# Self-attention weights applied on diagonal 32x32 tiles, and another order at the entry of a one-core layer kernel

## The chip, the cores and the metric

The kernel runs on one core of a Trainium2 chip. The metric is the device time of one execution in microseconds (us). The kernel before took 1345.84 us, the median of three runs that lie between 1345.80 and 1345.89. The profiled execution took 1344.86 us, of which 1343.0 us lie between its first and its last instruction (its span). All times in the rows count from the start of the span.

## The reference

There are 128 sequences of 32 rows with 256 features, and for each sequence a context of 257 rows. Three blocks follow one another, each added to its input: cross-attention from the rows to the context, self-attention among the 32 rows of a sequence, and a layer of eight experts with a limit of 160 rows each. There are 16 heads of 16 features. What the change touches is the last step of self-attention:

```python
scores = jnp.einsum('bhqd,bhkd->bhqk', q, k) * scale
weights = jax.nn.sigmoid(scores)
weights = weights / (jnp.sum(weights, axis=-1, keepdims=True) + EPS_RENORM)
attn = jnp.einsum('bhqk,bhkd->bhqd', weights, v)
attn = attn.transpose(0, 2, 1, 3).reshape(B, L, D)
return attn @ o_w.T + o_b
```

So for every sequence and head a 32x32 matrix of sigmoid weights is applied to 32 value rows of 16 features, and each result is divided by the sum of its 32 weights. Everything is float32.

## The kernel before

The 4096 rows are taken as 32 tiles of 128, that is, of four sequences (`B, L, D = 128, 32, 256`, `TB = 4` sequences in a tile, `H, HD = 16, 16`, `C = 2` halves of the features). The program of each engine is written out by hand, and the engines meet only at semaphores. The order of an engine's instructions is the order of its code: each waits for the one ahead of it, whatever it is for.

The loop `tiles` makes 34 turns, i = 0 to 33. A turn works on three tiles at once: the cross-attention of tile i, the first part of self-attention of tile i-1 (t1: queries, keys, values of the rows) and the rest of tile i-2 (t2: sigmoid weights, output, the choice of the expert). In each turn every engine goes through four batches j = 0 to 3, one per sequence of tile i. Within a batch PE does scores, keys and values of the next batch, the transposes of the probabilities and the weighted values, and in four places between them it does something for t1 or t2. The table `between` says what: the pair (j, place). Turns 32 and 33 have no batches and only finish the last tiles. After the loop the eight experts run one after another.

The scores of a batch are the matmuls of L428, its keys L401 and values L411, the transposes L444, the weighted values L459. DVE takes the maxima of the scores (L963), ACT the exponentials (L739), DVE scales them (L970, L974) and copies one half of the transposes (L980), ACT the other (L770). Keys and values need the context in a high and a low part: ACT copies the high part (`context_hi`, L755) and POOL subtracts it (`context_lo`, L1273).

The PSUM buffer `shared`, one bank, holds in turn whatever t1 and t2 need. `turn(name, count)` makes PE wait until the previous user of `shared` has been read, and notes the next reader. `spare` is a free quarter of `score`.

For self-attention of t2, PE computes the scores L515 in batch 0, in the layout keys of a sequence by heads and queries. ACT and DVE turn them into sigmoid weights `th` (L781 to L790, L1051), again keys by heads and queries. The weights are then laid out as block-diagonal 128x128 matrices, one per head, in `wbd`, which was cleared once: ACT copies the blocks of sequences 0, 1 and 2 (`sigmoid_blocks`, L799) and DVE that of sequence 3 (`sigmoid_block`, L1057). PE multiplies `wbd` by ones (`weight_sums`, L523) and by the values (`weighted_values2`, L532), in each case for two heads at a time on a 32-column group. Of two heads only one belongs to a feature row, so DVE and ACT pick even and odd heads (L1062, L1064 for the sums, L720 and L1073 for the values), DVE inverts the sums (L1069, twice 128x128) and multiplies (L1079). The result `att2` stands with features on the partitions, as the output projection (L477) needs it.

At the entry, PE projects the first queries (L390), does the last context row of all sequences (`last_rows`, L372 and L376), and then the first keys and values. The buffers are cleared by DVE in the first turn of the loop (`setup`, L912 to L920).

## Time and profile before

| what | value |
| --- | --- |
| median of three runs | 1345.84 us |
| profiled execution | 1344.86 us, span 1343.0 us |
| PE busy with matmuls | 1157.5 us (86%) |
| PE weight loads | 936.5 us (70%) |
| DVE busy | 945.0 us (70%) |
| ACT busy | 872.4 us (65%) |
| POOL busy | 569.7 us (42%) |
| chain that ended last, by engine | DVE 33%, PE 31%, ACT 20%, issue 9%, POOL 6% |
| mean granted TensorE clock | 0.970 |

A busy engine is not therefore the one that sets the time. The profile also follows the chain of work that ended last, back from the end: at each instruction it asks what released it. That chain is what an edit must shorten. In the rows below, a timeline row has the start in us, the length in us, the engine, the line, the operation, out<-in, and in brackets how long the engine sat idle before it and for whom. PEld is PE's loading of weights.

### The profile page before, as it was taken

The page shows a single profiled execution, that of the slowest core. Times are in us where ns is not written, and L with a number is a line of the kernel's source. Part 1 is how long each engine was busy: PE and PEld are TensorE (multiplying, and loading weights), DVE is VectorE, ACT ScalarE, POOL GpSimd, SP SyncE. Part 2 cuts the span into 40 slices and gives each one's busy share as a digit, 9 for nine tenths or more (in the row PEclk, how much of TensorE's full clock was granted, in tenths as well). Part 3 has the DMA queues.
Part 4 walks back from the last instruction along what each step waited for, and adds up shares of the span by engine and source line. Part 5 has one row for each costly group of instructions (what it writes and reads, how often), then busy time and mean ns, then how long its engine had stood idle before and what let it go on. Part 6 is the DMA issues. An engine that isn't in the chain of part 4 may idle for free.

```text
span 1343.0 us, 37302 instructions
## 1 busy us (share of the span) xinstructions
PE 1157.5 (86%) x14033; PEld 936.5 (70%) x14033; DVE 945.0 (70%) x2523; ACT 872.4 (65%) x2443; POOL 569.7 (42%) x1045
## 2 busy tenths in 40 slices
PE   6898889888888898889888888988898888864797
PEld 5676777767767777777767767767777677742697
DVE  3667777777777777777777777877777777763121
ACT  3676767777777667767777777667677777632131
POOL 1244454455444444444454444444444554431121
PEclk9899999999999999999999999999999999975899
DMA  6414211111211111111111111111111111000474
GB/s 148 126 47 144 84 57 43 51 54 51 52 40 45 49 52 47 50 47 39 46 48 50 49 30 50 49 49 46 50 40 39 48 48 45 14 9 13 115 225 153
DMA packets 71904, 81.93 MB, mean 61 GB/s; under 512 B 16987, under 2 KB 50732, under 8 KB 71728
## 3 DMA queue, kind: packets, MB, share of 16 engines
q1 hardware_dynamic: 65280, 75.19, 19.3%
q0 software_dynamic: 3200, 3.71, 0.8%
q8 instruction: 113, 1.85, 0.6%
q10 hardware_dynamic: 3248, 0.66, 0.2%
q14 instruction: 63, 0.52, 0.1%
HBM read 64.79 MB, written 16.56 MB: 61 GB/s over the span
## 4 chain that ended last, share of the span: by engine, by line
DVE 33%; PE 31%; ACT 20%; issue 9%; POOL 6%; SPq 0%; DVEq 0%; DMA 0%; ACTq 0%; POOLq 0%
ACT prob L739 8%; ACT wbd L799 4%; PE score L444 4%; PE vps L411 4%; PE kps L401 4%; DVE prob L974 4%; ACT qz L728 3%; DVE nmx L963 3%; PE shared L477 3%; PE shared L532 3%; PE shared L523 3%; PE score L670 3%; PE score L684 3%; DVE pr L1116 3%; POOL ctx_p L1273 2%
## 5 line engine op out<-in xcount | busy, mean ns | idle before, releaser
L739 ACT ACTIVATE prob<-score,nmx 128x257 f32<-128x257 f32 x512 | 236.2, 476 | 175.8 <-DVE nmx L963 175.0
L401 PE MATMUL kps<-ctx_p,wk_p 128*128 128x256 f32 x1536 | 213.6, 289 | 0.2 <-POOL ctx_p L1273 0.2
L411 PE MATMUL vps<-wv_p,ctx_p 128*128 128x256 f32 x1536 | 212.7, 288 | 0.0
L1273 POOL TENSOR_TENSOR ctx_p<-ctxT,ctx_p 128x512 fp32r<-128x512 f32 x128 | 152.1, 1188 | 119.8 <-ACT ctx_p L755 119.8
L411 PEld LDWEIGHTS vps<-wv_p,ctx_p 128*128 128x128 f32 x1536 | 192.6, 192 | 12.4 <-issue 12.4
L401 PEld LDWEIGHTS kps<-ctx_p,wk_p 128*128 128x128 f32 x1536 | 195.4, 192 | 5.4 <-issue 2.3
L963 DVE TENSOR_REDUCE nmx<-score 128x2 f32<-128x514 f32 x256 | 163.1, 679 | 15.7 <-PE score L428 15.7
L1291 POOL TENSOR_TENSOR plast<-const,prob 128x128 f32<-128x128 f32 x128 | 64.1, 501 | 257.7 <-DVE prob L974 257.7
L974 DVE TENSOR_SCALAR prob<-prob,rsum 128x257 f32<-128x257 f32 x512 | 158.3, 352 | 9.0
L444 PE MATMUL score<-const,prob 128*128 128x128 f32 x1024 | 145.7, 280 | 7.5 <-DVE prob L974 3.5
L444 PEld LDWEIGHTS score<-const,prob 128*128 128x128 f32 x1024 | 114.1, 142 | 44.4 <-DVE prob L974 28.6
L748 ACT ACTIVATE kT<-kps,b_k 128x256 f32<-128x256 f32 x256 | 109.0, 489 | 1.9 <-PE kps L401 1.0
L739 ACT ACTIVATION_READ_ACCUMULATOR prob<-score,nmx 128x1 f32 x512 | 105.2, 205 | 0.0
L459 PE MATMUL gather<-probT,vv 128*32 128x64 f32 x4096 | 90.0, 224 | 11.4 <-DVE probT L980 7.2
L459 PEld LDWEIGHTS gather<-probT,vv 128*32 128x32 f32 x4096 | 72.8, 109 | 34.9 <-issue 21.4
L770 ACT ACTIVATE probT<-score 128x512 f32<-128x512 f32 x128 | 76.9, 601 | 25.8 <-PE score L444 21.8
L428 PE MATMUL score<-kT,qz 32*64 32x257 f32 x2048 | 88.8, 402 | 0.0
L761 ACT ACTIVATE vv<-vps 128x512 f32<-128x512 f32 x128 | 76.0, 594 | 15.9 <-PE vps L411 15.9
L970 DVE RECIPROCAL rsum<-esum 128x2 f32<-128x2 f32 x256 | 41.8, 163 | 63.2 <-ACT prob L739 54.1
L1308 POOL TENSOR_TENSOR qks<-qk,const 128x256 f32<-128x256 f32 x32 | 43.6, 1362 | 100.4 <-DVE qk L1030 100.4
L755 ACT ACTIVATE ctx_p<-ctxT 128x512 fp32r<-128x512 f32 x128 | 80.6, 630 | 0.0
L1263 POOL TENSOR_TENSOR rstd<-ve,const 128x1 f32<-128x1 f32 x64 | 51.2, 799 | 58.5 <-DVE ve L1019 41.3
(163 smaller groups left out, 2188.4 us busy)
## 6 DMA issues: line engine op xcount, KB each, us to landing
ctxT<-in_ctxT SPq DMA_DIRECT2D x128, 257.0 KB, 3.0
w<-in_w SPq DMA_DIRECT2D x16, 1024.0 KB, 9.7
xq<-in_x SPq DMA_DIRECT2D x32, 128.0 KB, 3.3
xr<-in_x SPq DMA_DIRECT2D x32, 128.0 KB, 2.5
qbd<-qkT SPq DMA_DIRECT2D x256, 16.0 KB, 1.8
out<-row SPq DMA_DIRECT2D x32, 128.0 KB, 1.9
slots<-row SPq DMA_DIRECT2D x10, 257.0 KB, 5.6
x_a<-slots SPq DMA_DIRECT2D x8, 129.0 KB, 2.1
```

The costliest lines, as they stand in the source:

```text
L401: last = mm(kps[:, c, :], wk_p[:, x, n, c * P:(c + 1) * P], ctx_p[:, g, y, n, :], start=(n, x) == (0, LO), stop=(n, y) == (C - 1, LO))
L411: last = mm(vps[:, c, :], ctx_p[:, g, x, n, c * P:(c + 1) * P], wv_p[:, y, n, :], start=(n, x) == (0, LO), stop=(n, y) == (C - 1, LO))
L428: last = mm(score[64 * e:64 * e + 64, m, 0:S], qz[rows, half, e, j, :, :].rearrange("p h q -> p (h q)"), kT[rows, b_slot(j), e, :], start= ...
L444: last = nc.tensor.transpose(score[:, 2 * c, at:at + P], prob[:, 2 * c + g, n * P:(n + 1) * P], k["ident"])
L459: last = mm(gather[32 * g:32 * g + 32, c, :, j * L:(j + 1) * L], vv[:, b_slot(j), n, c * P + 32 * g:c * P + 32 * g + 32], probT[:, c, n, 2 ...
L739: last = af(prob[:, m, :], score[:, m, 0:S], ACT.Exp, bias=nmx[:, m:m + 1], scale=1.0, accum_out=esum[:, m:m + 1])
L748: last = af(kT[:, j % 2, c, 0:SM], kps[:, c, :], ACT.Identity, bias=b_k[:, c:c + 1], scale=1.0)
L755: af(ctx_p[:, g, HI, :, :], ctxT[:, r, :, g, 0:SM], ACT.Copy).then_inc(s["ctx_hi"], 1)
L770: af(probT[:, 1, :, :].rearrange("p n x -> p (n x)"), score[:, 2, :], ACT.Copy).then_inc(s["ptb_evac"], 1)
L963: v.tensor_reduce(nmx[:, 2 * c:2 * c + 2], score[:, 2 * c:2 * c + 2, 0:S], AX.X, ALU.max, negate=True).then_inc(s["max_done"], 1)
L974: last = v.tensor_scalar(prob[:, m, :], prob[:, m, :], rsum[:, m:m + 1], None, ALU.mult)
L1273: g.tensor_tensor(ctx_p[:, g_, LO, :, :], ctxT[:, r, :, g_, 0:SM], ctx_p[:, g_, HI, :, :].bitcast(F32), ALU.subtract).then_inc(s["ctx_part ...
```

## The change

Self-attention. The values of the rows get a 17th column of ones per head (`v2a`), so that one matmul gives the weighted values and the sum of the weights. `self_values` takes the weights `th` as they are, 32 rows by 32 columns for a sequence and a head, as the stationary operand, and the 17 columns of values as the moving one; the output goes to the same 32 partitions. For 16 heads and 4 sequences these are 64 matmuls, on the four tiles on the diagonal of PE's array. The output has rows on the partitions, so the sums lie in one column per head: DVE adds the small constant and inverts 16 columns (`inverse2`) and multiplies (`weigh2`). The result is then transposed by PE (two transposes into `spare`) and copied by ACT into `att2`. `wbd`, the block copies, the sums and the picking of even and odd heads are gone.

On PE the burst stands in place (1, 2), the transposes in (2, 1):

```order
L411 MATMUL vps<-wv_p,ctx_p 128x256 x12
L523 MATMUL shared<-wbd,const 32x256 x8
L444 MATMUL score<-const,prob 128x128 x8
L532 MATMUL shared<-wbd,v 32x256 x8
L459 MATMUL gather<-probT,vv 32x2x32 x16
L428 MATMUL score<-kT,qz 64x257 x8
L492 MATMUL shared<-aqk_p,y1T_p 128x512 x6
L401 MATMUL kps<-ctx_p,wk_p 128x256 x12
L411 MATMUL vps<-wv_p,ctx_p 128x256 x12
L477 MATMUL shared<-ao,att 128x256 x2
```

These are PE's rows of before, from the values of batch 1's turn to the output projection in batch 2. Below are the same places in the change.

```order
L411 MATMUL vps<-wv_p,ctx_p 128x256 x12
L528 MATMUL shared<-v2a,th 32x17 x64
L444 MATMUL score<-const,prob 128x128 x8
L459 MATMUL gather<-probT,vv 32x2x32 x16
L428 MATMUL score<-kT,qz 64x257 x8
L492 MATMUL shared<-aqk_p,y1T_p 128x512 x6
L401 MATMUL kps<-ctx_p,wk_p 128x256 x12
L483 MATMUL score<-const,att2n 128x128 x2
L411 MATMUL vps<-wv_p,ctx_p 128x256 x12
L477 MATMUL shared<-ao,att 128x256 x2
```

The two bursts around the transposes of the probabilities became one ahead of them, and two transposes stand between keys and values of batch 2.

On ACT, from the end of batch 0 to the end of batch 1 and the picking of even heads behind it, before:

```order
L715 ACTIVATE xnT<-shared 128x256
L799 ACTIVATE wbd<-th 32x16x32 x2
L739 ACTIVATE prob,esum<-score,nmx 128x257 x4
L728 ACTIVATE qz<-shared,b_qz,const 128x4x32 x4
L799 ACTIVATE wbd<-th 32x16x32
L715 ACTIVATE y1T<-score 128x256
L748 ACTIVATE kT<-kps,b_k 128x256 x2
L775 ACTIVATE sq,msq<-y 128x256
L761 ACTIVATE vv<-vps 128x512
L755 ACTIVATE ctx_p<-ctxT 128x512
L770 ACTIVATE probT<-score 128x512
L720 ACTIVATE att<-shared,const 128x256
```

In the change the three L799 and the L720 are not there, and the rest of these rows stands in the same order:

```order
L711 ACTIVATE xnT<-shared 128x256
L735 ACTIVATE prob,esum<-score,nmx 128x257 x4
L724 ACTIVATE qz<-shared,b_qz,const 128x4x32 x4
L711 ACTIVATE y1T<-score 128x256
L744 ACTIVATE kT<-kps,b_k 128x256 x2
L771 ACTIVATE sq,msq<-y 128x256
L757 ACTIVATE vv<-vps 128x512
L751 ACTIVATE ctx_p<-ctxT 128x512
L766 ACTIVATE probT<-score 128x512
```

That is the list of a turn without self-attention of t2.

Entry. On PE the first keys come ahead of the last rows; the change's first rows are these:

```order
L383 MATMUL shared<-const,xn 128x128 x2
L390 MATMUL shared<-xnT,wq 128x128 x4
L401 MATMUL kps<-ctx_p,wk_p 128x256 x12
L372 MATMUL shared<-lastT,wk 128x128 x4
L376 MATMUL shared<-lastT,wv 128x128 x4
L411 MATMUL vps<-wv_p,ctx_p 128x256 x12
```

Before, the twelve L401 stood behind the L376. ACT splits the first half of the context right after its copy of the normalised rows, ahead of the second weight and of the queries. The four small DMAs of the query bias count on a semaphore of their own (`bq_in`), so the projection waits only for its weights. DVE clears `qbd2` as its first instruction, and the other small buffers around the first normalisation and behind the weights; the clearing of `wbd` is gone, and `setup` keeps only the weights of later blocks.

The diff, without semaphore names and the bodies of removed functions:

```diff
...
         qbd2 = sb("qbd2", [P, C, HH, P])
-        v2 = sb("v2", [P, D])
+        v2a = sb("v2a", [P, H, HD + 1])
         th, tabs, sneg = (sb(n, [P, 2 * D]) for n in ("th", "tabs", "sneg"))
-        wbd = sb("wbd", [P, H, P])
-        ssum, att2 = sb("ssum", [P, C, P]), sb("att2", [P, C, P])
+        ssum, rsum2 = sb("ssum", [P, H]), sb("rsum2", [P, H])
+        att2n, att2 = sb("att2n", [P, D]), sb("att2", [P, C, P])
...
         counts = gather[:, 0, 0, 0:E]
-        sh_pair = shared[:, :].rearrange("p (c g n) -> p c g n", c=C, g=2)
+        sh_heads = shared[:, 0:H * (HD + 1)].rearrange("p (h d) -> p h d", d=HD + 1)
...
                 sp.dma_start(b_q[32 * m:32 * m + 32, :], a["bq"][64 * m:64 * m + 64].rearrange("(e x) -> x e", e=C),
-                             allow_slow_non_contiguous=True).then_inc(s["wq_in"], 16)
+                             allow_slow_non_contiguous=True).then_inc(s["bq_in"], 16)
...
-            def weight_sums(t):
-                pe.wait_ge(s["sig_done"], TB * (t + 1))
...
-            def weighted_values2(t):
+            def self_values(t):
+                pe.wait_ge(s["sig_flat"], t + 1)
                 pe.wait_ge(s["v2_done"], t + 1)
-                for c in range(C):
-                    for g in range(4):
-                        last = mm(shared[32 * g:32 * g + 32, c * D:(c + 1) * D], v2[:, c * P + 32 * g:c * P + 32 * g + 32],
-                                  wbd[:, 8 * c + 2 * g:8 * c + 2 * g + 2, :].rearrange("p h n -> p (h n)"),
+                if once(t):
+                    pe.wait_ge(s["zeroed"], 2)
+                for h in range(H):
+                    for j in range(TB):
+                        rows = slice(32 * j, 32 * j + 32)
+                        last = mm(shared[rows, h * (HD + 1):(h + 1) * (HD + 1)], th[rows, h * L:(h + 1) * L], v2a[rows, h, :],
...
             turn("qT_done", 1)
-            pe.wait_ge(s["wq_in"], 16 * 8)
+            pe.wait_ge(s["wq_in"], 16 * 4)
             project_queries(0)
+            pe.wait_ge(s["wparts_done"], 1)
+            keys(0, 0)
...
             pe.wait_ge(s["wparts_done"], 2)
-            keys(0, 0)
...
                     (1, 1): s1 and (lambda: (spare_free(xa, i, 1), transpose_rows(y1, "y1_done", t1, "y1t_ps", spare_c))),
-                    (1, 2): s2 and (lambda: (turn("sm_step", 2 * (t2 + 1)), weight_sums(t2))),
-                    (1, 3): s2 and (lambda: (turn("ext2_step", 2 * (t2 + 1)), weighted_values2(t2))),
+                    (1, 2): s2 and (lambda: (turn("att2n_done", t2 + 1), self_values(t2))),
                     (2, 0): s1 and (lambda: (turn("qk_done", t1 + 1), project_qk(t1))),
+                    (2, 1): s2 and (lambda: (spare_free(xa, i, 2), transpose_rows(att2n, "att2n_done", t2, "at2_ps", spare_c))),
...
                 act.wait_ge(s["s2_ps"], t + 1)
-                act.wait_ge(s["sig_done"], TB * t)
+                act.wait_ge(s["pv2_ps"], t)
...
                 af(sneg[:, :], sneg[:, :], ACT.Exp, scale=float(-SCALE)).then_inc(s["sneg_exp"], 1)
-            def sigmoid_blocks(t, batches):
-                if once(t):
-                    act.wait_ge(s["zeroed"], 2)
-                act.wait_ge(s["sig_flat"], t + 1)
-                for j in batches:
-                    b = slice(32 * j, 32 * j + 32)
-                    af(wbd[b, :, b], th[b, :].rearrange("p (h q) -> p h q", h=H), ACT.Copy).then_inc(s["sig_done"], 1)
...
             copy_rows(xnT[:, :, :], sh_c, "qt_ps", 0, "xnT_done")
+            context_hi(0, 0)
...
             act.wait_ge(s["wkv_in"], 16 * 6)
-            context_hi(0, 0)
+            keys(0, 0)
...
             context_hi(0, 1)
-            keys(0, 0)
...
                         even_heads(att, gather[:, :, 0, :], "pv_done", TB * (t1 + 1), "ext_step")
-                    if j == 2 and s2:
-                        act.wait_ge(s["o2_ps"], t2)
-                        even_heads(att2, sh_pair[:, :, 0, :], "pv2_ps", t2 + 1, "ext2_step")
...
                         queries(i + 1, 1 - half)
-                    if j == 1 and s2:
-                        sigmoid_blocks(t2, (2,))
...
                         sigmoid_tanh(t2)
+                    if j == 2 and s2:
+                        act.wait_ge(s["o2_ps"], t2)
+                        copy_rows(att2[:, :, :], spare_c, "at2_ps", t2, "att2_done")
...
                         copy_rows(xnT[:, :, :], sh_c, "qt_ps", i + 1, "xnT_done")
-                    if j == 0 and s2:
-                        sigmoid_blocks(t2, (0, 1))
...
-                if j == 0:
-                    v.memset(qbd2[:], 0.0).then_inc(s["zeroed"], 1)
-                    v.memset(wbd[:], 0.0).then_inc(s["zeroed"], 1)
-                if j == 1:
-                    v.memset(seen[:, :], 0.0).then_inc(s["seen_done"], 1)
-                    v.memset(row[:, :], 0.0).then_inc(s["slots_init"], 1)
-                    v.tensor_copy(tri_bf[:, :], k["tri"]).then_inc(s["bf_consts"], 1)
-                    v.tensor_copy(ones_bf[:, :], k["ones"]).then_inc(s["bf_consts"], 1)
-                    dve.wait_ge(s["slots_init"], 1)
-                    v.tensor_copy(row[:, 2 * D + 1:ROW], k["sentinel"]).then_inc(s["slots_init"], 1)
...
                 dve.wait_ge(s["v2_ps"], t + 1)
-                v.tensor_tensor(v2[:, :], spare, r_v2[:, :], ALU.add).then_inc(s["v2_done"], 1)
+                v.tensor_tensor(v2a[:, :, 0:HD], spare.rearrange("p (h d) -> p h d", d=HD),
+                                r_v2[:, :].rearrange("p (h d) -> p h d", d=HD), ALU.add).then_inc(s["v2_done"], 1)
...
-            def sigmoid_block(t, j):
-                dve.wait_ge(s["sig_flat"], t + 1)
-                b = slice(32 * j, 32 * j + 32)
-                v.tensor_copy(wbd[b, :, b], th[b, :].rearrange("p (h q) -> p h q", h=H)).then_inc(s["sig_done"], 1)
-            def sums2(t):
...
-            def inverse2(t, c):
...
-            def extract2(t):
...
+            def inverse2(t):
+                dve.wait_ge(s["pv2_ps"], t + 1)
+                v.tensor_scalar(ssum[:, :], sh_heads[:, :, HD], 2e-8, None, ALU.add).then_inc(s["ssum_step"], 1)
+                dve.wait_ge(s["ssum_step"], 2 * t + 1)
+                v.reciprocal(rsum2[:, :], ssum[:, :]).then_inc(s["ssum_step"], 1)
...
             def weigh2(t):
-                v.tensor_tensor(att2[:, :, :], att2[:, :, :], ssum[:, :, :], ALU.mult).then_inc(s["att2_done"], 1)
+                dve.wait_ge(s["ssum_step"], 2 * t + 2)
+                dve.wait_ge(s["at2_ps"], t)
+                v.tensor_tensor(att2n[:, :].rearrange("p (h d) -> p h d", d=HD), sh_heads[:, :, 0:HD],
+                                rsum2[:, :].unsqueeze(2).to_broadcast([P, H, HD]), ALU.mult).then_inc(s["att2n_done"], 1)
...
+            v.memset(qbd2[:], 0.0).then_inc(s["zeroed"], 1)
...
             norm_x_apply(0)
-            dve.wait_ge(s["wq_in"], 16 * 8)
+            v.memset(v2a[:, :, HD:HD + 1], 1.0).then_inc(s["zeroed"], 1)
+            v.memset(seen[:, :], 0.0).then_inc(s["seen_done"], 1)
+            v.memset(row[:, :], 0.0).then_inc(s["slots_init"], 1)
+            dve.wait_ge(s["wk_in"], 16 * 4)
+            weight_lo(wk_p[:, LO], wk[:, :, :], wk_p[:, HI], 1)
+            dve.wait_ge(s["bq_in"], 16 * 4)
...
                 v.tensor_scalar(b_qz[:, :, h], b_q[:, :], k[heads], None, ALU.mult).then_inc(s["bq_done"], 1)
-            dve.wait_ge(s["wk_in"], 16 * 4)
-            weight_lo(wk_p[:, LO], wk[:, :, :], wk_p[:, HI], 1)
...
             weight_lo(wv_p[:, LO], wv[:, :, :], wv_p[:, HI], 2)
+            dve.wait_ge(s["const_in"], 16)
+            v.tensor_copy(tri_bf[:, :], k["tri"]).then_inc(s["bf_consts"], 1)
+            v.tensor_copy(ones_bf[:, :], k["ones"]).then_inc(s["bf_consts"], 1)
+            dve.wait_ge(s["slots_init"], 1)
+            v.tensor_copy(row[:, 2 * D + 1:ROW], k["sentinel"]).then_inc(s["slots_init"], 1)
...
                         norm1(t1)
-                    if j == 2 and s2:
-                        weigh2(t2)
...
                         residual1(t1)
-                    if j == 1 and s2:
-                        sigmoid_block(t2, 3)
-                        sums2(t2)
...
                     if j == 1 and s2:
-                        inverse2(t2, 0)
-                        extract2(t2)
-                        inverse2(t2, 1)
+                        inverse2(t2)
+                        weigh2(t2)
```

## Rows read from the trace of the kernel before

**Rows 1.** Windows: length, busy time of PE, PEld, DVE, ACT, POOL; clock; DMA

```profile
64.84:73.06 8.22, 6.56 (x95) 5.71 (x90) 3.88 (x10) 6.24 (x20) 3.03 (x8) 1.00 0.31 80
73.06:81.24 8.18, 7.63 (x97) 6.07 (x91) 5.72 (x12) 5.53 (x15) 4.19 (x5) 1.00 0.29 82
610.72:620.69 9.97, 8.66 (x128) 6.67 (x122) 6.76 (x16) 9.00 (x26) 7.54 (x18) 1.00 0.08 23
620.69:629.75 9.06, 8.60 (x100) 6.70 (x95) 8.25 (x19) 5.61 (x16) 4.09 (x6) 1.00 0.25 75
```

**Rows 2.** Chain of work in order of time, turn 16: start, length, what

```profile
611.56 0.63 ACT wbd L799
...
616.23 0.64 ACT wbd L799
...
617.00 1.10 PE shared L523 x16
...
618.13 0.49 DVE ssum L1062
...
621.38 0.86 DVE ssum L1069
```

**Rows 3.** Timeline of PE and of its weight loads, turn 16

```profile
607.67 1.10 PE L477 MATMUL shared<-wo,att 128*128 128x256 f32 x4 [0.25 <-DVE att L992]
608.61 1.04 PE L444 MATMUL score<-const,prob 128*128 128x128 f32 x8
...
610.09 0.70 PE L459 MATMUL gather<-probT,vv 128*32 128x64 f32 x32 [0.22 <-DVE probT L980]
610.72 0.69 PE L428 MATMUL score<-kT,qz 32*64 32x257 f32 x16
...
613.95 0.44 PE L483 MATMUL score<-const,y 128*128 128x128 f32 x2
614.14 1.67 PE L411 MATMUL vps<-wv_p,ctx_p 128*128 128x256 f32 x12
...
632.25 0.53 PEld L540 LDWEIGHTS shared<-gw,y2T 128*128 128x128 f32 x4
```

**Rows 4.** Timeline of PE in the third quarter of turn 1

```profile
78.64 1.38 PE L444 MATMUL score<-const,prob 128*128 128x128 f32 x8 [0.45 <-DVE prob L974]
```

**Rows 5.** Line L250, the context's DMAs, first 12 us: times to landing

```profile
L250 SPq DMA_DIRECT2D ctxT<-in_ctxT x4: 427/432/967, 4.4 to 8.3; - x4
...
DMA to landing us min/median/max: 3.3/4.0/4.6
```

**Rows 6.** Timeline of POOL and of weight loads, turn 16

```profile
619.99 1.18 POOL L1273 TENSOR_TENSOR ctx_p<-ctxT,ctx_p 128x512 fp32r<-128x512 f32 x1
...
622.70 0.42 PEld L401 LDWEIGHTS kps<-ctx_p,wk_p 128*128 128x128 f32 x2
```

**Rows 7.** Timeline of PE and DVE at the entry

```profile
15.03 2.07 PE L372 MATMUL shared<-lastT,wk 128*128 128x128 f32 x8 [1.65 <-ACT qz L728]
...
18.47 2.28 PE L401 MATMUL kps<-ctx_p,wk_p 128*128 128x256 f32 x12
...
22.11 0.69 PE L428 MATMUL score<-kT,qz 32*64 32x257 f32 x16
...
28.26 0.69 PE L428 MATMUL score<-kT,qz 32*64 32x257 f32 x16
...
29.90 1.76 DVE L913 MEMSET wbd<- 128x2048 f32 x1 [0.38 <-issue]
31.58 0.63 DVE L963 TENSOR_REDUCE nmx<-score 128x2 f32<-128x514 f32 x1
```

**Rows 8.** Timeline of DVE and PE in the drain, turn 33

```profile
1222.13 0.69 DVE L1051 SCALAR_TENSOR_TENSOR th<-tabs,sneg 128x512 f32<-128x512 f32 x1 [3.74 <-ACT sneg L790]
...
1224.93 1.93 PE L523 MATMUL shared<-wbd,const 128*32 128x256 f32 x16 [5.01 <-ACT wbd L799]
...
1232.56 0.77 PE L477 MATMUL shared<-ao,att 128*128 128x256 f32 x1 [2.65 <-DVE att L1079]
```

More of the change, by code:

```diff
@@ L188, in build @@
         counts = gather[:, 0, 0, 0:E]
[L189 removed]
+        sh_heads = shared[:, 0:H * (HD + 1)].rearrange("p (h d) -> p h d", d=HD + 1)
         names = """const_in wq_in wkv_in weights_in bf_consts scaled zeroed klast_done vlast_done last_ps
[L192 removed]
+            xq_in bq_in xr_in xn_stat xn_pow xn_done qt_ps xnT_done q_ps qT_done bq_done
             k_done k_evac klast_cp v_done v_evac s_done max_done exp_done rsum_done norm_done plast_done
@@ L195, in build @@
             xrb_done o1_ps x1_step x1_done x1_pow y1_done sq_done rms_step rrms_done x1b_done y1t_ps y1T_done
-            qk_ps qk_done qkc_done qks_done qks_odd rope_done v2_ps v2_done qkt_ps qkT_done qbd2_in s2_ps sig_flat sig_done
-            sm_ps sm_step ssum_done pv2_ps ext2_step att2_done o2_ps x2_step x2_done x2_pow y2_done x2_out
+            qk_ps qk_done qkc_done qks_done qks_odd rope_done v2_ps v2_done qkt_ps qkT_done qbd2_in s2_ps sig_flat
+            pv2_ps ssum_step att2n_done at2_ps att2_done o2_ps x2_step x2_done x2_pow y2_done x2_out
             y2t_ps y2T_done g_ps route_step logit_done ex_done oh_done cum_ps pos_step cum_read seen_done pos_done
```

19 lines of the change are left out of this document (removed).

## The prediction

> **What bounds the kernel now.** I read the page's chain first, then the starts of the score matmuls, then the chain of one tile in order of time, then the timelines. On the page no engine carries the chain alone: DVE has 33% of it, PE 31%, ACT 20%. So the time is a string of hand-overs, and what counts is which of them an edit takes out of the string. The string repeats once per turn of the loop. A turn has four batches, each begun by its score matmuls (L428); I call the stretch from one start to the next a quarter, j=0 to 3. The turn used below, i=16, has its second quarter (j=1) from 610.72 to 620.69 us and its third (j=2) to 629.75: 9.97 and 9.06 us [rows 1]. Turn i=1 has no self-attention of a tile two back, and its same quarters took 8.22 and 8.18 us, with the clock granted in full in all four [rows 1]. Self-attention of tile i-2 thus costs 2.63 us in these two quarters, and this is what the change works on. The turns i=2 to 31, 30 of them, have both the batches and this work.
>
> In the chain of the second quarter the reader is to see pieces of self-attention standing in line [rows 2]: ACT lays weights out block by block (two pieces of 0.63 us, one behind the other, and later one of 0.64), PE sums them (1.10), DVE evacuates the sums in two pieces of 0.49, PE weighs the values with a burst as large as the first, and DVE's reciprocal (0.86) holds up the maxima of the third quarter.
>
> **The self-attention, part by part.** Removed per turn: four block copies, 16 wide matmuls, two passes over the sums, two 128x128 reciprocals, and the even and odd extractions. Added: 64 matmuls of 32 rows, 32 weight columns and 17 moving columns; a 16-column addition and reciprocal; one 256-column product; two transposes and ACT's copy of them. Three questions set the sum.
>
> *How long the 64 matmuls take (T).* The 8 matmuls of L428 stand as x16 in the trace, so 64 are 128 records. Loading 128 weight columns takes 0.53/4 = 0.13 us [rows 3], so 32 take 0.033. The 32 records of L459, 64 columns on four column groups, take 0.70 us [rows 3]: 0.022 per record, 0.0875 per record of one group, and 17/64 of that is 0.023. If the four diagonal tiles run side by side, 128 records cost 128/4 times something between 0.033 (load hides stream) and 0.056 (one after the other): 1.06 to 1.8 us. That different row groups do run side by side is seen in L428: 16 records of 257 columns within 0.69 us [rows 3]. I take T = 1.4. A wider bound above is L459's whole rate, 128 x 0.022 = 2.8 us; with no overlap at all it is 128 x 0.033 to 0.056, 4.2 to 7.2 us.
>
> A rule of the Trainium skill speaks against the many small matmuls: "TensorEngine Tiling (Array Packing)", section Performance Considerations, charges each matmul about 60 cycles however few its columns. By it T would be 128 x 25 ns = 3.2 us, an estimate from that page at 2.4 GHz. The trace does not agree: L459 runs at 22 ns per record with 64 columns each. By the rule the two quarters below would take 19.26 us against 19.03, and no gain would be left; that outcome is in the 0.02 at the end.
>
> *The second quarter.* Two things bound it below. First, ACT: without the block copies its list in this quarter is that of turn i=1, which took 8.22 us. Second, PE: the values of the batch end at 614.14 + 1.67 = 615.81, 5.09 after the quarter began; from the first transposes of the probabilities to the next scores takes 610.72 - 608.61 = 2.11 us where nothing intervenes [rows 3]. With T between them: 5.09 + 1.4 + 2.11 = 8.6 us. Before it writes `shared`, PE has to wait until ACT has read the queries from it; ACT came to the piece behind them at 616.23 [rows 2], and without the two block copies ahead of its exponentials it is through some 0.6 us earlier, at about the time at which the values end. So 8.6 replaces 9.97: 1.37 us gone.
>
> *The third quarter.* DVE enters it without a backlog. The sums, reciprocals and product of the old kernel are gone from its line, the three new operations read 16, 16 and 256 columns and follow the copy of the second quarter's probabilities, so they lie in the time in which DVE waits for the new scores. PE, however, gets two transposes, 0.19 us by the interval from 613.95 to 614.14 of the same shape, and keeps the output projection, 608.61 - 607.67 = 0.94 us by its twin [rows 3]. Turn i=1 had neither, but waited 0.45 us for DVE where they fit [rows 4]. So 8.18 + 0.19 + 0.94 - 0.45 = 8.86 us, against 9.06: 0.20 gone. The two transposes wait for ACT's first exponentials of the batch, since `spare` lies in a bank of scores, and the values queue behind them; the row at 613.95, behind the same wait, shows no idle time. ACT's copy of the transposes lies between the keys and the values, hidden by PE's values. If that cover goes, it costs the length of the copy, below 0.6 us.
>
> Together 1.57 us per turn, 47.1 us in 30 turns. The other two quarters are unchanged and start earlier.
>
> **The entry.** The first context half is split on ACT ahead of the queries. Its DMAs are issued from 4.4 us and land 4.6 us later at the most [rows 5]; the second of the two is issued about a microsecond later, so it is there at about 10.0. With some 0.6 us for ACT's copy and 1.18 us for POOL's difference [rows 6] the keys can start at 11.8 and, at 2.28 us [rows 7], end at 14.1. The last rows come behind them, so they start at 14.1 instead of 15.03. What follows them took, up to the first scores at 22.11, 7.1 us at most [rows 7] and now has no keys in it: scores at 21.2 or earlier, 0.9 to 3.2 us gone; I take 1.2, because the second half of the context still waits behind the last rows on ACT and the last key behind that on POOL. The b_q columns no longer hold the projection, only DVE's two small products.
>
> The clearing of the buffers is the larger item. Scores of the second batch began at 28.26, but DVE's maxima only at 31.58, after two memsets, of which the second ran 29.90 to 31.66 [rows 7]. Without them the maxima can begin when the scores' burst of 0.69 us is through, at 28.95. So 2.6 us go. The memset that stays runs before the first x lands, the smaller ones wait for nothing that follows; if they were in the way, at most 1.8 us would come back.
>
> **The drain.** In turn i=33 nothing hides the chain. Sigmoid weights are ready at 1222.13 + 0.69, and the projection starts at 1232.56 [rows 8]. PE is slower there: the 16 records of L523 took 1.93 us [rows 8], not 1.10. So T is 1.4 x 1.93/1.10 = 2.5; three DVE operations of at most 0.5 each, about 1.1; transposes 0.7; copy 0.4; hand-overs 0.3. The projection starts at 1222.9 + 5.0 = 1227.9: 4.7 us gone. For turn i=32 I take the value of a repeated turn, 1.5.
>
> **Sum.** 47.1 + 1.2 + 2.6 + 4.7 + 1.5 = 57.1 us off the profiled execution's 1344.86 gives 1287.8. The median shown, 1345.84, is 0.98 above that execution (whose span is 1343.0), so 1288.7; I say 1289.
>
> **Rivals.**
> *A, POOL takes the place of the removed waits.* The keys in the third quarter need POOL's lower part of the context, which ended at 619.99 + 1.18 = 621.17 [rows 6], 10.45 us after the second quarter began. It hangs on the slot numbers and the indirect DMA before it, not on the work removed. In the new order the keys would want it at 8.6 + 2.0 = 10.6 (as far behind the scores as before, 622.70 - 620.69 [rows 6]). That fits with 0.15 us to spare; for it: no slack; against it: all its predecessors stay where they are or move forward. Half a microsecond late takes 0.5 from each turn: 1289 + 15 = 1304; one whole gives 1319.
>
> *B, the four tiles take turns.* T is 4.2 to 7.2 us. The two quarters are then 7.2 + T + 8.86 against 19.03: slower per turn by 1.2 to 4.2 us. With 4 us gained at entry and the drain's gain lost that is 1345.84 + 37 - 4 = 1379, up to 1345.84 + 127 - 4 = 1469. It decides from T = 3.3, or 26 ns per record. For it: no matmul of before writes from four row groups into one bank, as these do into `shared`; L428's row groups write separate buffers of `score`. Against it: each diagonal tile has its own 32 output partitions, and column groups with their own partitions of one bank overlap in L459.
>
> The Trainium skill has a rule that would bring it about: "TensorEngine Tiling (Array Packing)", section Restrictions and Gotchas, says that different row tiles cannot access the same bank of PSUM at one time. Whether that covers tiles with other partitions, no run here shows.
>
> *C, a fixed cost per record.* T = 2.8 at L459's whole rate. The quarters are 18.86 against 19.03, so 0.17 x 30 = 5 us plus 8 at the ends: 1333.
>
> *D, the whole of it goes.* Both quarters fall to those of turn i=1: 2.63 x 30 + 10 = 89 us, 1257. Against it, PE still has T and the transposes to do.
>
> **Chances.** The forecast 0.66, own range 1272 to 1302 (T from 1.06 to 1.8 and the entry's 0.9 to 3.2, with 0.2 us per turn for what I overlooked). A 0.15; C 0.07; B 0.05; D 0.05; that the turns are paced by something unseen and nothing comes of it, 0.02. From 1266 to 1318 lies the forecast, most of A and a part of D, 8 in 10. Faster by over 0.2%, which is about what a measurement tells from no change, holds in all but B and the last: 0.93; same 0.02; slower 0.05.
>
> **What would show it.** The 64 matmuls as one burst of 1.1 to 1.8 us behind the values; the second quarter at 8.6 us and the third at 8.9; maxima 0.8 us after their scores in the third quarter; no memset between 27 and 32 us; the projection of the last turn within 6 us of its sigmoid. It is wrong if the burst lasts over 3 us, if PE's keys wait for POOL in the third quarter, or if the first two quarters shrink and j=3 or j=0 grow by as much.

## The result, and the profile after

The changed kernel takes 1327.03 us (median of 4 runs, 1323.34 to 1330.77); the kernel before, run beside it, 1345.87 (4 runs, 1345.80 to 1346.71). The ratio is 0.9858, with a 95% interval of 0.9835 to 0.9882. So the change gains 19 us where 57 were forecast, and the time lies outside the forecast range. The profiled execution took 1326.77 us, with a span of 1324.9 against 1343.0. The four runs of the changed kernel lie within 7.5 us of each other, those of the kernel before within 1.

| stretch, us | before | after | difference | forecast |
|---|---|---|---|---|
| start to the first scores | 22.11 | 19.56 | -2.55 | -1.2 |
| turn 0 | 31.14 | 26.46 | -4.68 | -2.6 |
| turns 1 and 2 | 68.92 | 68.09 | -0.83 | -1.6 |
| turns 3 to 30 | 1028.92 | 1023.13 | -5.79 | -44.0 |
| turn 31 to the end | 191.87 | 187.63 | -4.24 | -7.8 |

The stretches around the steady turns gave 12.3 us together, of 13.2 forecast, though the entry gave more than was said and the end less. The loss is in the 28 steady turns: 0.21 us gained in each, not 1.57. The windows of the kernel after show second and third quarters, of turns 7 and 8, the second of turn 20, and then turns 3 to 30 in one. Columns are as in [rows 1], with the GB/s of all DMAs as the last:

```profile
268.21:277.81 9.60, 8.21 (x225) 7.11 (x219) 5.32 (x15) 6.70 (x22) 7.30 (x18) 1.00 0.13 43
277.81:286.26 8.45, 8.32 (x102) 7.02 (x97) 6.87 (x17) 5.71 (x16) 4.31 (x6) 1.00 0.26 80
303.98:313.97 9.99, 8.61 (x225) 7.44 (x219) 5.36 (x15) 6.70 (x22) 7.69 (x18) 0.93 0.09 28
313.97:324.60 10.63, 10.63 (x100) 8.80 (x97) 6.91 (x16) 5.70 (x16) 4.20 (x6) 0.74 0.21 64
...
744.65:753.42 8.77, 7.98 (x224) 6.96 (x218) 5.26 (x15) 6.71 (x22) 6.47 (x18) 1.00 0.08 22
...
114.12:1137.25 1023.13, 925.42 (x14506) 778.39 (x14505) 723.60 (x2045) 677.57 (x1988) 484.81 (x897) 0.97 0.18 52
```

Two things are to be seen. In most turns at full clock the second quarter is about 9.60, where 9.97 stood [rows 1] and 8.6 was forecast; the third is 8.45, where 9.06 stood and 8.86 was forecast. Such a turn takes 35.75 us, about 1.0 less than before. But in turn 8 the granted clock of the third quarter is 0.74, a mixture of 2.4 and 1.2 GHz, and the quarter takes 2.2 us more. In 15 of the 28 turns the mean clock is below 1.00; before, it was 1.00 in all of them. The next view, PE's timeline of turn 13, shows what fills the second quarter (start, length, what, count, idle time ahead):

```profile
490.86 1.68 PE L411 MATMUL vps<-wv_p,ctx_p 128*128 128x256 f32 x12
492.62 0.56 PE L528 MATMUL shared<-v2a,th 32*32 32x17 f32 x45
493.55 0.26 PE L528 MATMUL shared<-v2a,th 32*32 32x17 f32 x6 [0.36 <-issue]
494.31 0.86 PE L528 MATMUL shared<-v2a,th 32*32 32x17 f32 x77 [0.51 <-issue]
495.11 1.09 PE L444 MATMUL score<-const,prob 128*128 128x128 f32 x8
496.64 0.70 PE L459 MATMUL gather<-probT,vv 128*32 128x64 f32 x32 [0.44 <-DVE probT L953]
```

The burst of 64 matmuls (128 records, L528) starts behind the values, as forecast, and runs quickly, but it breaks off twice. From its first record to the transposes it takes 2.49 us instead of 1.4. The profile names no releaser ("issue"): it shows no semaphore that PE waits for there. POOL's timeline of the same stretch gives the hint:

```profile
492.99 1.12 POOL L1311 DMA_INDIRECT slots<-row,sloti  x1 [0.86 <-ACT y1T L711]
494.12 0.21 POOL L1230 COPY kT<-klast 128x2 f32<-128x2 f32 x1
```

The first break begins when GpSimd issues its indirect transfer of finished rows, the second ends 0.2 us after that issue is through. The breaks go with the moment of the issue and not with the place in the burst. In turn 13 it comes 0.37 us behind the burst's start, and the first break follows the 45th record. In turn 23 it comes 0.67 us behind the start (at 859.28), and the first break follows the 76th:

```profile
858.61 0.83 PE L528 MATMUL shared<-v2a,th 32*32 32x17 f32 x76
859.85 0.25 PE L528 MATMUL shared<-v2a,th 32*32 32x17 f32 x5 [0.41 <-issue]
860.60 0.62 PE L528 MATMUL shared<-v2a,th 32*32 32x17 f32 x47 [0.49 <-issue]
```

In turn 20 GpSimd issues it 0.51 us ahead of the burst; PE still has values to work on, the burst has one break in place of two, and the second quarter takes 8.77 us (the fifth row of the windows). In turn 13 no DMA packet moves from the issue to the end of the second break (492.99 to 494.31); the transfer's own packets start 1.7 us behind its issue:

```profile
DMA packets 0, 0.00 MB, mean 0 GB/s; under 512 B 0, under 2 KB 0, under 8 KB 0
```

In the kernel before, the transfer was issued while PE stood idle for the block copies ahead of L523. These are POOL's and PE's rows in turn 16; PE's idle time reaches from 615.81 to 617.00:

```profile
615.97 1.14 POOL L1349 DMA_INDIRECT slots<-row,sloti  x1 [0.86 <-issue]
617.00 1.07 PE L523 MATMUL shared<-wbd,const 128*32 128x256 f32 x16 [1.19 <-ACT wbd L799]
```

So nothing of this could be seen there.

### The profile page after: what moved, and what is told of

It is laid out like the page before. It is cut to its first block and busy times, and to the rows that moved or that the text cites. A ratio compares the mean times of both kernels' runs of the same rounds, so it can differ in the third digit from the quotient of the medians.

```text
span 1324.9 us, 43348 instructions
## 1 busy us (share of the span) xinstructions
PE 1160.6 (88%) x17169; PEld 980.9 (74%) x17169; DVE 851.6 (64%) x2395; ACT 801.9 (61%) x2347; POOL 568.9 (43%) x1045
## 3 DMA queue, kind: packets, MB, share of 16 engines
q8 instruction: 138, 2.26, 0.7%
## 5 line engine op out<-in xcount | busy, mean ns | idle before, releaser
L401 PE MATMUL kps<-ctx_p,wk_p 128*128 128x256 f32 x1536 | 217.4, 292 | 0.3 <-POOL ctx_p L1235 0.2
L401 PEld LDWEIGHTS kps<-ctx_p,wk_p 128*128 128x128 f32 x1536 | 200.0, 196 | 6.1 <-issue 1.9
L953 DVE COPY probT<-score 128x512 f32<-128x512 f32 x96 | 66.4, 691 | 126.2 <-PE score L444 125.9
L444 PE MATMUL score<-const,prob 128*128 128x128 f32 x1024 | 140.8, 281 | 2.3 <-DVE prob L947 2.1
L444 PEld LDWEIGHTS score<-const,prob 128*128 128x128 f32 x1024 | 119.1, 144 | 11.4 <-DVE prob L947 4.0
L459 PE MATMUL gather<-probT,vv 128*32 128x64 f32 x4096 | 99.7, 235 | 21.3 <-DVE probT L953 18.0
L459 PEld LDWEIGHTS gather<-probT,vv 128*32 128x32 f32 x4096 | 77.7, 116 | 48.0 <-issue 39.8
L428 PE MATMUL score<-kT,qz 32*64 32x257 f32 x2048 | 94.7, 427 | 1.3 <-issue 1.3
L528 PE MATMUL shared<-v2a,th 32*32 32x17 f32 x4096 | 53.9, 183 | 30.4 <-issue 27.9
```

The costliest lines, as they stand in the source:

```text
L401: last = mm(kps[:, c, :], wk_p[:, x, n, c * P:(c + 1) * P], ctx_p[:, g, y, n, :], start=(n, x) == (0, LO), stop=(n, y) == (C - 1, LO))
L428: last = mm(score[64 * e:64 * e + 64, m, 0:S], qz[rows, half, e, j, :, :].rearrange("p h q -> p (h q)"), kT[rows, b_slot(j), e, :], start= ...
L444: last = nc.tensor.transpose(score[:, 2 * c, at:at + P], prob[:, 2 * c + g, n * P:(n + 1) * P], k["ident"])
L459: last = mm(gather[32 * g:32 * g + 32, c, :, j * L:(j + 1) * L], vv[:, b_slot(j), n, c * P + 32 * g:c * P + 32 * g + 32], probT[:, c, n, 2 ...
```

## The experiments

Theory S: while GpSimd issues the indirect transfer, TensorE takes in no new matmuls; long ones that are queued cover it, a burst of short ones does not. Rival I: 128 short records outrun their own supply of instructions. Turn 23 speaks for S already. Open beside both: what lowers the clock. The edits below are shortened; lines that only carry a condition are left out.

**1. The transfer issued later.**

```
-  slot_numbers(t2 - 1); send(t2 - 1)     # POOL, j == 0
+  slot_numbers(t2 - 1)                   # j == 0
+  if j == 2 and i >= 3: send(t2 - 1)     # j == 2, behind last_key
```

> The changed kernel with one edit: GpSimd issues the indirect transfer of the rows (send, L1311) two quarters later, at the start of the third quarter, where TensorE runs matmuls of 256 and 512 columns. Theory S (while GpSimd issues that transfer, TensorE gets no new records; long matmuls already queued cover it, short ones do not): the burst of 64 matmuls takes 1.1 to 1.6 us with no pause over 0.15 us in it, the second quarter falls from 9.60 to 8.6 us in all steady turns (28 x 1.0 us). Theory SC (S, and the pauses are also what drops the granted clock): clock 1.00 in turns 3 to 30, time 1275 to 1285. Theory SN (S, but the clock drops because the matmuls are 32x32 and narrow): dips stay, time 1295 to 1303. Theory I (128 short records outrun their own supply of instructions, wherever the transfer stands): the pauses stay at the 45th and 51st record, time 1323 to 1331.

Measured: 1272.76 us (1269.85 to 1275.09), ratio to before 0.946 (0.9439 to 0.9481). PE's timeline of turn 13:

```profile
475.18 1.67 PE L411 MATMUL vps<-wv_p,ctx_p 128*128 128x256 f32 x12
476.92 1.26 PE L528 MATMUL shared<-v2a,th 32*32 32x17 f32 x128
478.12 1.09 PE L444 MATMUL score<-const,prob 128*128 128x128 f32 x8
479.65 0.70 PE L459 MATMUL gather<-probT,vv 128*32 128x64 f32 x32 [0.44 <-DVE probT L953]
480.28 0.69 PE L428 MATMUL score<-kT,qz 32*64 32x257 f32 x16
480.90 1.66 PE L492 MATMUL shared<-aqk_p,y1T_p 128*128 128x512 f32 x6
482.40 1.60 PE L401 MATMUL kps<-ctx_p,wk_p 128*128 128x256 f32 x12
```

and its windows, second and third quarter, then turns 3 to 30:

```profile
471.99:480.28 8.29, 7.77 (x223) 6.86 (x219) 5.31 (x15) 6.66 (x22) 6.14 (x17) 1.00 0.06 20
480.28:488.73 8.45, 8.32 (x101) 7.02 (x97) 6.87 (x17) 5.70 (x16) 5.45 (x7) 1.00 0.27 88
...
113.32:1086.86 973.54, 889.25 (x14506) 754.04 (x14505) 724.62 (x2045) 676.47 (x1988) 485.05 (x897) 1.00 0.18 55
```

The burst is one piece of 128 records, 1.20 us to the next instruction; the second quarter is 8.29; the clock of turns 3 to 30 is 1.00. The transfer is now issued at 481.30, beside L492, and the third quarter, 8.45, is as long as without it (experiment 2), so L492's matmuls of 512 columns hide it. S holds, and with the breaks the dips are gone (SC, whose range began at 1275). The kernel is 54 us faster than the change as it was made; it is the best of those run that compute everything.

**2. Which part of the transfer does it.** Three kernels leave the indirect transfer out or put another copy in its place.

```
 e3:  - g.indirect_dma_start(slots, ...)    + pool.sem_inc(s["sent"], 16)
 e5:  - g.indirect_dma_start(slots, ...)    + sp.dma_start(slots[n*P:(n+1)*P, :], row)   # SyncE's queue
 e11: - g.indirect_dma_start(slots, ...)    + g.dma_start(slots[n*P:(n+1)*P, :], row)    # GpSimd, same place
```

> The changed kernel without the indirect transfers of the rows in the loop (the experts then work on cleared rows, and their results go nowhere; the rest is computed). Theory S: as in the kernel with the later transfer, second quarter 8.6 us, and what remains between the two is what the later place still costs (0 to 5 us); 1270 to 1303 according to the clock. Theory I: the two pauses in the burst stay, 1323 to 1331.

> The changed kernel, in which the rows are copied to the slot memory in plain order by SyncE's queue, 257 KB as before, instead of GpSimd's indirect transfer (so the rows lie in wrong slots). It is issued within a microsecond of the old place, and its packets move while the burst of 64 matmuls runs. Theory P (what holds TensorE back is GpSimd's issuing of the indirect transfer): no pauses of 0.55 and 0.68 us in the burst, clock 1.00 in the steady turns, 1264 to 1285. Theory D (the traffic of the rows does it): pauses as in the changed kernel, 1315 to 1335.

> The changed kernel, in which GpSimd issues a plain copy of the 257 KB of rows at the old place in its order, instead of the indirect transfer (so the rows lie in wrong slots). Theory G (any transfer that GpSimd issues holds TensorE while it is written out): pauses in the burst from the moment of the issue, 1315 to 1335. Theory X (only the indirect form does): no pauses of 0.5 us or more in most turns, 1264 to 1285.

Measured: 1266.09 (1264.58 to 1268.93), 1268.48 (1268.25 to 1268.79) and 1272.42 (1270.08 to 1273.67). PE's timeline of the last one:

```profile
475.66 1.26 PE L528 MATMUL shared<-v2a,th 32*32 32x17 f32 x128
476.85 1.09 PE L444 MATMUL score<-const,prob 128*128 128x128 f32 x8
```

The burst has no break, though the copy is issued at 475.74, 0.08 us behind its start. Of the 28 steady turns one has a break of over 0.5 us (0.56, in turn 25). POOL's groups have the copy's row (count, busy time, mean ns of one, idle ahead):

```profile
L1312 POOL DMA_DIRECT2D slots<-row x32 | 21.8, 680 | 18.5 <-issue 18.5
```

It is issued in each turn at the old place in POOL's order, 0.68 us long. The plain copies move more than the indirect transfer did: all 128 rows, 263 KB in every turn, where the indirect transfer of turn 13 moved 70 KB, since rows over an expert's limit are not sent. SyncE's copy of turn 13 moves all of it while the burst runs, and the burst has no break there either. So neither the traffic nor GpSimd's issuing as such holds TensorE: the indirect form does. GpSimd's issue of the plain copy is 0.44 us shorter than that of the indirect one; whether a plain issue of equal length would hold TensorE, no run tests. P and X hold, D and G fall; the first kernel lies below its forecast of 1270 to 1303. Turns 3 to 30 take 975.0 us without any transfer (first kernel) and 973.5 with the later one: moving it hides it whole.

**3. The same edit on the kernel before.** Its diff is that of experiment 1.

> The kernel before with the indirect transfer issued at the start of the third quarter, the same one edit as in the changed kernel with the later transfer. Theory W (in the kernel before TensorE waits for the block copies while the transfer is issued, so the transfer cost nothing there): 1343 to 1348, second quarter 9.97. Rival (the kernel before paid for it too): second quarter shorter by up to 1.0 us, 1315 to 1335. Third quarter longer by up to 0.5 us if GpSimd's later work becomes late: 1345 to 1360.

Measured: 1347.19 (1344.98 to 1347.84), ratio 1.0014 (1.0005 to 1.0024). Its second quarter of turn 16:

```profile
612.26:622.23 9.97, 8.66 (x128) 6.67 (x123) 6.76 (x16) 9.00 (x26) 6.41 (x17) 1.00 0.06 16
```

It is 9.97 with the transfer gone from it, as W said. The same transfer cost the second quarter nothing where PE waited, and 1.3 us (9.60 against 8.29) where the change had taken the wait away.

**4. What lowers the clock.** One kernel, from experiment 1, breaks the burst by a wait of another kind; the other, from the change as it was made, queues wide matmuls ahead of the burst.

```
 e7:  + if h == 5 and j == 2: pe.wait_ge(s["v_evac"], TB*(t+2) + 3)       # inside the 64
 e9:  + for _ in range(5): mm(shared[:, 272:512], k["ident"], th[:, 0:240])   # ahead of the 64
```

> The changed kernel with the later transfer, and in the burst, after 22 of its 64 matmuls, TensorE waits for ScalarE's copy of the values (L757), which ends 1.84 us after the burst's start: a pause of about 1.47 us that has nothing to do with the transfer. Second quarter 8.29 + 1.47 = 9.76 us. Theory CP (a pause of TensorE at this place lets the granted clock fall, whatever makes it): clock at half in stretches of more than 12 of the 28 steady turns, as in the changed kernel; 1325 to 1340. Theory CS (it was the transfer): clock 1.00 in the steady turns, 1308 to 1318.

> The changed kernel, the transfer in its place, with five more matmuls of 128x128 weights and 240 columns ahead of the burst (into columns of the bank that nobody reads, 5 x 0.24 = 1.2 us by L477's interval). They are queued when the transfer is issued, so TensorE works through the first pause; a rest of the second pause (up to 0.5 us) falls into the burst. Second quarter 9.6 to 10.1 us. If standing still is what lets the clock fall: clock 1.00 in nearly all steady turns, 1305 to 1317. If the clock falls because the burst's own matmuls are small and narrow, pauses or not: dips as in the changed kernel, 1327 to 1342.

Measured: 1350.51 (1348.92 to 1351.75) and 1341.14 (1336.17 to 1341.85). In PE's timeline the wait shows as a break with a releaser:

```profile
467.65 0.56 PE L530 MATMUL shared<-v2a,th 32*32 32x17 f32 x44
469.54 0.89 PE L530 MATMUL shared<-v2a,th 32*32 32x17 f32 x84 [1.32 <-ACT vv L759]
```

Turns 3 to 30 of this kernel in one window:

```profile
113.25:1165.41 1052.16, 943.11 (x14506) 789.48 (x14505) 725.01 (x2045) 676.85 (x1988) 484.87 (x897) 0.94 0.17 51
```

The clock is 0.94, lower than in the changed kernel. The windows of the kernel with wide matmuls, second and third quarter of a turn, then turns 3 to 30:

```profile
499.34:509.86 10.52, 10.00 (x234) 8.67 (x228) 5.31 (x15) 6.70 (x22) 8.11 (x19) 1.00 0.08 22
509.86:518.31 8.45, 8.32 (x102) 7.02 (x96) 6.88 (x17) 5.71 (x16) 3.48 (x4) 1.00 0.26 80
...
117.51:1151.82 1034.31, 951.91 (x14787) 805.29 (x14786) 725.00 (x2045) 677.93 (x1988) 484.45 (x897) 1.00 0.17 51
```

With the wait, all 28 turns have a clock below 1.00, without any transfer near: CP. The burst is 1.52 us longer than in experiment 1 (2.60 from first to last record, against 1.08), the mean turn 37.58 against 34.77, 2.81 more. By difference about 1.3 us per turn are clock, and the time lies above my 1325 to 1340. With the wide matmuls one turn of 28 is below 1.00. They cover the whole issue, and the same narrow burst runs without a break in 27 turns. They took 2.23 us, not 1.2, since each is two records of 0.22. So the total lies above the 1305 to 1317 that I gave to this outcome, and inside the range of the rival. But the clock is not the rival's, and the mean turn grew by 2.17 us (36.94 against 34.77), about what the wide matmuls took. So it is TensorE's standing still inside the burst that lets the clock fall, not the narrow matmuls alone. A break does not do so every time: in the change as made, 13 of the 28 turns kept 1.00, 12 of them with the same two breaks as the others. What decides between them is open. So is why the kernel before kept 1.00, though PE stood idle 1.19 us ahead of L523; matmuls of 256 columns stood on both sides there.

**5. The burst twice.**

```
-  for h in range(H):
+  for h in [x for x in range(H)] * 2:
```

> The changed kernel with the 64 matmuls of the self-attention values issued twice (the second time over the same results). Theory S: still two pauses of 0.55 and 0.68 us in a steady turn, none in the second half; the second quarter grows by the plain 1.1 to 1.6 us of 128 more records, 1327 + 30 x 1.35 = 1368 (1358 to 1378). Theory I: as many pauses again in the second half, +2.4 us in a turn, 1399 or more. If the narrow tiles lower the clock, the mean granted clock falls below 0.946 with either.

Measured: 1449.17 (1444.09 to 1455.88), far above S's range; I's "1399 or more" holds for the time, but not its breaks. PE's timeline in turns 7, 8 and 9:

```profile
293.16 0.56 PE L528 MATMUL shared<-v2a,th 32*32 32x17 f32 x45
294.07 0.26 PE L528 MATMUL shared<-v2a,th 32*32 32x17 f32 x6 [0.35 <-issue]
294.84 1.65 PE L528 MATMUL shared<-v2a,th 32*32 32x17 f32 x161 [0.51 <-issue]
298.62 0.83 PE L528 MATMUL shared<-v2a,th 32*32 32x17 f32 x44 [2.12 <-issue]
...
333.86 0.56 PE L528 MATMUL shared<-v2a,th 32*32 32x17 f32 x45
334.79 0.26 PE L528 MATMUL shared<-v2a,th 32*32 32x17 f32 x6 [0.37 <-issue]
335.55 1.39 PE L528 MATMUL shared<-v2a,th 32*32 32x17 f32 x140 [0.50 <-issue]
339.58 1.08 PE L528 MATMUL shared<-v2a,th 32*32 32x17 f32 x65 [2.64 <-issue]
...
376.66 1.20 PE L528 MATMUL shared<-v2a,th 32*32 32x17 f32 x118 [0.51 <-issue]
378.69 1.37 PE L528 MATMUL shared<-v2a,th 32*32 32x17 f32 x87 [0.83 <-issue]
```

The two breaks of the transfer stay at the 45th and 51st record: S is right on them. But there is a third break of 0.8 to 2.6 us that moves, from behind the 212th record to the 191st and the 169th. It goes on so by 21 or 22 records per turn (behind the 148th it starts anew at the 254th), and turn 2, which issues no transfer, has this break alone. A fixed hold would not wander; a boundary in the stream of instructions would. The changed kernel's page counts 138 packets of instructions with 2.26 MB on queue 8, 16.4 KB each. In the kernel with the double burst the DMA view of 296.0 to 297.4, where the third break of the first burst shown begins (its last record starts at 296.29), has one such packet:

```profile
q8 instruction: 1, 0.02, 5.8%
```

So rival I was not wrong, only not what made the two breaks of this change: that a burst of 256 short records outruns its supply is what fits the third break. The Trainium skill, "Runtime: NRT & Kernel Launch", section Instruction fetch mechanics, has the instructions fetched in blocks of 16 KiB with the cost of a boundary mostly hidden. The block's size agrees with the 16.4 KB; that it is hidden does not, in this burst. With the breaks of both kinds the clock of all 28 turns fell below 1.00. The third break and the clock go with the time above S's range; their shares were not separated.

**6. The burst behind the transposes.** The same edit on experiment 1 (first kernel) and on the change as it was made (second).

```
-  (1, 2): ... self_values(t2)
+  (1, 3): ... self_values(t2)
```

> The changed kernel with the later transfer and the burst one place later, behind the transposes of the probabilities, where TensorE waits 0.71 us for their copy. Theory: the 0.71 us are filled; ScalarE's list of 8.22 us is what binds the second quarter, so it falls from 8.29 (and up to 9.34 where a fetch of instructions is late) to 8.22 us: 1262 to 1269. Rival: DVE's sums of the self-attention come 1.1 us later, then the transposes in the third quarter and the output projection wait: third quarter longer by 0.3 to 0.6 us, 1275 to 1290.

> The changed kernel, the transfer in its place, with the burst one place later, behind the eight transposes of the probabilities (1.09 us). Theory Q (matmuls that are queued cover the hold of the transfer; only what TensorE has yet to take in is held): the transposes run through, the burst keeps a pause of 0.3 to 0.7 us, second quarter 8.3 to 8.8 us, clock nearly full, 1273 to 1292. Rival (matmuls of 128 columns are held as well): second quarter 9.2 to 9.6, 1300 to 1327.

Measured: 1273.99 (1273.12 to 1280.78) and 1279.10 (1273.35 to 1281.14). PE's timeline of the second:

```profile
480.93 1.03 PE L444 MATMUL score<-const,prob 128*128 128x128 f32 x8
481.89 0.55 PE L528 MATMUL shared<-v2a,th 32*32 32x17 f32 x43
482.83 0.93 PE L528 MATMUL shared<-v2a,th 32*32 32x17 f32 x85 [0.39 <-issue]
483.69 0.83 PE L459 MATMUL gather<-probT,vv 128*32 128x64 f32 x32
```

The transfer, issued at 481.54, meets the transposes first; one break is left, and it lies where PE would wait for the copies anyway. Undisturbed second quarters are 8.22 in both, the length of ScalarE's list; the second kernel came out as Q said. The first missed its 1262 to 1269: the mean turn is 34.98, against 34.77 in experiment 1. In every sixth turn the burst now breaks by 1.1 to 1.4 us behind its 115th to 119th record, and it wanders by one record each time, like the third break of experiment 5.

**7. The entry alone.** The entry's part of the change's diff on the kernel before, with the old block buffer cleared at entry as well.

```
+  v.memset(row[:, :], 0.0) ...
+  v.memset(wbd[:], 0.0) ...                # both ahead of the first turn
```

> The kernel before with the entry part of the change alone (first context split ahead of the queries, keys ahead of the last rows, buffers cleared at once, with the larger clear of the old block buffer at entry too); the self-attention stays as before. By the comparison of the two traces (first scores at 19.56 against 22.11 us, then turn 0 shorter by 4.7 us, of which a part is clock): 1338 to 1341. By the prediction's own terms (1.2 + 2.6 us): 1342.

Measured: 1336.51 (1335.95 to 1336.91), ratio 0.9934 (0.9917 to 0.9950): 8.5 us, more than twice the 3.8 of the prediction's terms, and outside the 1338 to 1341 as well. The third quarter of turn 0 in a window of the kernel before:

```profile
38.53:47.13 8.60, 7.69 (x85) 6.53 (x82) 4.06 (x12) 5.31 (x16) 2.00 (x5) 0.70 0.27 78
```

The same quarter in this kernel:

```profile
32.83:39.46 6.63, 5.63 (x86) 4.61 (x80) 4.07 (x12) 5.07 (x16) 2.24 (x5) 1.00 0.36 102
```

The same work, 1.97 us shorter, with a clock of 1.00 and not 0.70. It fits that DVE no longer clears buffers, so that PE does not wait for it and the clock does not fall afterwards; no run tests this alone. Turn 1 is 1.41 us shorter too (32.95 against 34.36), again at 1.00. This part does not come with every execution: in the changed kernel, with the same entry, the clock of turn 1 fell and the turn took 35.85. In all eleven profiles with this entry the first scores lie between 18.30 and 21.09 us, and turn 2 begins between 78.0 and 82.5, where the kernel before had 87.6.

## Why the prediction was wrong

- *The second quarter, 5.09 + T + 2.11: the step that failed is T.* T was 1.4 (1.06 to 1.8). In turn 13 of experiment 1 the terms are 4.86 to the end of the values, 1.27 from there to the transposes, and 2.16 to the next scores, 8.29 together. In the change as made they are 4.86, 2.57 and 2.16, 9.59 together. So by itself T was well bounded: the burst is 1.08 from first to last record. The transfer stretches that to 2.38, and T to 2.57. I bounded the matmuls' own rate and did not ask what else goes on while they run. The 5.09 was 0.23 too long: the values now begin 3.18 us into the quarter instead of 3.42, and no run tests why. Cost: 9.60 for 8.6, 1.0 us in each of 28 turns, 28 us.
- *The clock, taken as 1.00 in the steady turns without a word.* 15 turns fell below. The mean turn is 36.54, an undisturbed one 35.75, so 0.79 are disturbance, 22 us in 28 turns. Nearly all of it lies in the 15 turns, which take 37.25 in the mean where the 13 others take 35.72. In experiment 1, at full clock, 0.30 of disturbance are left (34.77 against 34.47). If as much of it is in the changed kernel, an estimate, the clock's part is about 0.5 us per turn, 14 us. The other 8 are mostly further breaks in the second quarter, without a named releaser, like those of experiment 6.
- *The third quarter, 8.86: better, 8.45.* Of turn 1 I used the 0.45 us that DVE kept L444 waiting [rows 4]. The same row has eight matmuls in 1.38 us where 1.04 is usual [rows 3]: 0.34 more of waiting stood inside it (the weight loads of the second four waited 0.31 us for DVE's L974). With it the sum is 8.52. This gives 0.41 in a turn, 12 us, back. DVE's maxima began 0.77 us behind the scores (498.04 and 497.27 in turn 13), as said. The other two quarters kept their 10.86 and 6.85.
- *The sum for turns 3 to 30:* -44.0 + 28 - 12 + 22 = -6; measured -5.8. The last three terms are read from the traces afterwards, so their sum is bookkeeping and no test.
- *The entry:* scores at 19.56, within 19 to 21.2, in a range of executions that is itself nearly 3 us wide (experiment 7); the maxima's 2.6 us came (the second quarter of turn 0 went from 10.27 to 7.56); the 2 us of clock in the next quarter were not foreseen.
- *The drain:* the projection starts 4.35 us behind the sigmoid's end instead of 9.74, 5.4 us gained for 4.7 forecast. The burst took 1.69 there, not 2.5, with no transfer beside it. Turn 31 gave part of this back: its third quarter took 10.49 us, at a clock of 0.76, where experiment 1 has 8.45.
- *The rivals.* A did not happen: the keys of the third quarter show no wait for POOL in the steady turns. It feared the indirect transfer for what it delays on POOL, not for what it does to PE. B is refuted: 128 records from four row groups into one bank in 1.08 us, 8.4 ns each, where B wanted 4.2 us or more. The Trainium skill's rule for it ("TensorEngine Tiling (Array Packing)", Restrictions and Gotchas) does not show in this case. C named nearly the measured time, 1333, but for a cost of 22 ns per record that the burst does not have; that the numbers meet is luck. D is near what experiment 1 shows: 2.29 of the 2.63 us of the two quarters are gone.
- *A reading that does not hold.* The prediction set 25 ns for each matmul against L459's 22 ns per record and said that the trace does not agree. But 22 ns is the rate of four column groups together; one group takes 87.5 ns per record. In the burst one tile likewise takes 33.8 ns per record (1.08 us for its 32), and only the four together 8.4. What the runs contradict is that 128 records cost 25 ns one after the other.
- *The signs of being wrong.* None of the three that the prediction named came: the burst stayed below 3 us, the keys did not wait for POOL, and the first two quarters did not shrink at the cost of the others. They all guarded terms that were in the sum; what failed was beside it.

With the transfer elsewhere the forecast would have been too cautious: 1272.76 for 1289, at the lower edge of its range.

## What to carry to other kernels

When an edit takes an engine's wait away, list what the other engines do in that stretch: the wait was cover for them, and something that cost nothing in it can cost its full length afterwards. Try GpSimd's indirect transfers beside long matmuls or beside a wait, not beside a burst of short ones. And expect a break in TensorE's work to cost more than its length: in experiment 4, 1.5 us of standing still cost 2.8 per turn.

## What the runs showed of the hardware that was not expected

- Issuing an indirect transfer (1.12 us on GpSimd) stopped a burst of short matmuls on TensorE, in two breaks of 0.55 and 0.68 us from record to record, before any packet of the transfer moved; a plain copy of all the rows from the same engine (0.68 us), and one from SyncE, did not. What the two engines share in the indirect form is open.
- 32x32 matmuls of 17 columns on the four diagonal tiles ran at 8.4 ns per record and 16.9 ns per matmul, all four tiles together.
- The granted clock fell after breaks of little more than a microsecond inside a burst: in 15 of 28 turns with breaks of 0.55 and 0.68 us, in all 28 with one of 1.5 us (0.94 in the mean). With 2.2 us of wide matmuls ahead of the same burst it kept 1.00 in 27 of 28.
